# The head of a fused adaptive-norm block: conditioning vector, modulation columns and first fills rearranged

## The chip, the cores and the metric

One Trainium2 chip, all 8 of its cores, each with the same program on its own share of the batch. The metric is device time in microseconds of the slowest core; the time before is 356.5 us, median of three runs.

## The reference, cut to what matters

```
mod = (silu(c) @ wmod).reshape(16, 6, 1, 256)        # c: 16 x 256, wmod: 256 x 1536
sa, ca, ga, sb, cb, gb = mod[:, 0] ... mod[:, 5]
ga, gb = sign(ga)*max(|ga|, 0.25), sign(gb)*max(|gb|, 0.25)
h = layernorm(x) * (1 + ca) + sa                      # x: 16 x 1024 x 256
x = x + ga * attention(h, w_attn, b_attn, w_proj, b_proj)   # 16 heads of 16, causal
h = layernorm(x) * (1 + cb) + sb
x = x + gb * ffn(h)          # three products, operands rounded to fp4 in blocks of 16
```

A core has 2 of the 16 batch entries (B = 2), 1024 tokens each, 256 channels (CC = 2 chunks of 128), and all weights. The sums are fp32; a big product is made of three passes on operands split in a high and a low part.

## The kernel before, in words

Each engine has one queue in a fixed order. A head is written out at the start of each engine's function; after it `every_stage` issues stages in the order of the strings in `ORDER`, a letter a stage, the same for all cores. Engines meet by semaphores alone. PE is TensorE.

The head computes the modulation that the first layer norm needs, while x and the weights arrive by 13 DMAs that SP issues in one row without a wait: c, x for the first 512 tokens in two pieces, the first 512 columns of w_mod (`raw_cols`), biases, w_attn, the rest of x, the rest of w_mod, w_proj, w_gate, w_up. In this order of events:

- ACT takes tanh of c (L1250), then fills `kst` (L1254) with ones and `qst` (L1254) with zeros, 4096 columns each. `kst` and `qst` hold the keys and queries of the scores; the rows not filled here are written later by SP's `stack` transfers (L1036). ACT's stages follow: `ln1` (L1297), two `h_T` (L1305, L1311), two `qk` (L1320).
- DVE makes silu(c) (L1427, L1429), waits for PE's transpositions and copies them to `cond_T` (L1431). Its stages follow in the order `aNmiTTIaqq`: the statistics of the first layer norm (`ln1_stats`, L1553 to L1560), its share of the norm (`ln1`, L1476), `mod_cols` (L1436 to L1450), `split_attn` (L1462, L1464), two `h_T` (L1566), `split_v`, the next `ln1_stats`, two `qk` (L1572).
- POOL makes the identity and two clears, then waits for DVE's statistics and makes 1/std (`rstd`, L1146) and the offset.
- PE runs ten identity products (`keep_warm`, L1778, results unused), transposes silu(c) (L1787) into `psY`, waits for the copy, runs seven more identity products, waits for the columns of w_mod, and multiplies (L1797): the 128 x 128 pieces of w_mod are the weights, two columns of `cond_T` are streamed. Then two transpositions of biases (L1802), the stages `TTkkkqqVrVqqkss`: two `h_T` (L1841), three `warm` of four identity products each, `qk`, `qk` (L1855), `v`, a stage that is skipped in this pass, `v`, `qk`, `qk`, two `warm`, and the first `scores` (L1909), which wait for the stacks.

A fp32 product is two records in the trace, a transposition is one. In `mod_cols` DVE also copies a bias row (L1436), moves the products to `mod_cols` (L1439, L1440), the biases to `bias_cols` (L1443), spreads `cond_T` over 32 columns a chunk (`cond_wide`, L1446) for a later product (`mod_rows`, L1814, which streams the rest of w_mod, 256 columns at a time, in four column groups of the array), and clears `psY` (L1450), where the `values` products will sum. `stack` (SP) waits for the evictions of `qk` and for both fills (`places_cleared` 2).

The statements of the head that the change takes apart:

```
keep_warm(10)
pe.wait_ge(cond_made, 2)     # silu(c) ready; then 2 transpositions
pe.wait_ge(cond_made, 3)     # cond_T copied
keep_warm(7)
pe.wait_ge(loaded["mod_cols"], 16)
```

## Time and profile before

| | |
|---|---|
| three runs | 356.18, 356.5, 360.05 us |
| profiled execution | 355.5 us |
| its spans, core 0 to 7 | 350.3, 352.7, 351.9, 352.7, 353.8, 352.1, 352.3, 352.5 us |
| busy on the slowest core (4) | PE 331.1, DVE 257.8, ACT 256.4, POOL 199.4 us |
| granted clock of the cores | 0.990 to 0.997 |

### The profile page before, as it was taken

To read this page: it belongs to the slowest core of one execution; us is meant where nothing else is said; L and a number is where in the kernel's file an instruction comes from. 1 tells how busy PE (TensorE), PEld (TensorE's weight loads), DVE (VectorE), ACT (ScalarE), POOL (GpSimd) and SP (SyncE) were. 2 spreads that over 40 slices of the span, in tenths; PEclk is the share of its full clock that TensorE was granted. 3 is DMA by queue.
4 is the path that set the end of the run, shared out by engine and by line. 5 is a ranking of instruction groups with operands and counts; after the bars stand their busy time and mean duration, and the time that the engine had idled before them with its cause. 6 is when DMAs were issued, how large, how long until landed. Compare 5 with 4: busy or idle time off the path is not lost. (4 is left out here: it accounts for less than half of the span.)

```text
span 353.8 us, 8011 instructions; the slowest of 8 cores (350.3 to 353.8 us)
## 1 busy us (share of the span) xinstructions
PE 331.1 (94%) x2692; PEld 231.8 (66%) x2692; DVE 257.8 (73%) x530; ACT 256.4 (72%) x387; POOL 199.4 (56%) x326
## 2 busy tenths in 40 slices
PE   6997998799989999999999999999999999998893
PEld 6983543346445665666758776777776867997762
DVE  3825988778847594667739966897986898988570
ACT  9558999899997988876867878785758685343220
POOL 2032576333153618696798578768546857663620
PEclk9899999999999999999999999999999999999997
DMA  6988714326480130402713431002003000200002
GB/s 164 313 242 207 184 40 104 88 67 149 95 246 18 39 109 5 95 16 60 197 47 65 91 116 53 12 2 67 11 3 85 0 11 7 63 2 31 2 1 70
DMA packets 26177, 28.10 MB, mean 79 GB/s; under 512 B 8704, under 2 KB 17934, under 8 KB 26126
## 3 DMA queue, kind: packets, MB, share of 16 engines
q1 hardware_dynamic: 26126, 27.48, 30.0%
q8 instruction: 24, 0.39, 0.5%
q14 instruction: 27, 0.22, 0.2%
HBM read 10.30 MB, written 2.23 MB: 35 GB/s over the span
## 5 line engine op out<-in xcount | busy, mean ns | idle before, releaser
L1346 ACT ACTIVATE prob<-psS 128x1024 f32<-128x1024 f32 (+2 forms) x160 | 144.4, 947 | 19.2 <-PE psS L1909 15.4
L1158 POOL TENSOR_SCALAR_AFFINE_SELECT prob<-prob 128x128 f32<-128x128 f32 (+1 forms) x176 | 64.5, 395 | 43.4 <-ACT prob L1346 43.2
L1929 PE MATMUL psY<-prob,v_ones 128*17 128x256 f32 (+1 forms) x960 | 76.0, 425 | 2.5 <-POOL prob L1158 2.3
L1855 PE MATMUL psW<-wgu,xqT 128*128 128x352 f32 x384 | 70.5, 331 | 1.0 <-DVE dn_gated L1693 0.5
L1909 PE MATMUL psS<-qst,kst 64*128 64x256 f32 (+1 forms) x480 | 62.0, 352 | 5.7 <-ACT prob L1346 4.0
L1855 PEld LDWEIGHTS psW<-wgu,xqT 128*128 128x128 f32 x384 | 60.8, 188 | 6.6 <-issue 3.5
L1909 PEld LDWEIGHTS psS<-qst,kst 64*128 64x128 f32 x480 | 35.7, 184 | 42.5 <-ACT prob L1346 21.5
L1929 PEld LDWEIGHTS psY<-prob,v_ones 128*17 128x17 f32 x960 | 20.5, 96 | 35.0 <-issue 14.5
L1224 POOL TENSOR_TENSOR arena<-arena,h_scales 128x64 f32<-128x64 f32 (+1 forms) x30 | 27.7, 923 | 2.4
L881 DVE SCALAR_TENSOR_TENSOR arena<-arena,by_blocks 128x704 f32<-128x704 f32 (+1 forms) x30 | 28.1, 936 | 1.0
L1855 PE MATMUL psW<-wdown,hqT 128*128 128x256 f32 x204 | 27.1, 286 | 0.1
L1222 POOL TENSOR_TENSOR arena<-arena,h_step 128x704 f32<-128x704 f32 x15 | 23.0, 1534 | 6.4 <-DVE arena L891 6.1
L870 POOL TENSOR_TENSOR x_res<-x_res,dn_gated 128x256 f32<-128x256 f32 x15 | 11.5, 763 | 26.4 <-DVE dn_gated L1693 26.3
L1855 PEld LDWEIGHTS psW<-wdown,hqT 128*128 128x128 f32 x204 | 25.4, 191 | 1.3 <-issue 1.0
L1855 PE MATMUL psW<-hT,wqkv 128*128 128x512 f32 x96 | 25.8, 407 | 0.0
L891 DVE SCALAR_TENSOR_TENSOR arena<-step,arena 128x704 f32<-128x704 bf16 (+1 forms) x22 | 20.8, 943 | 6.7 <-ACT step L886 6.5
L876 DVE TENSOR_REDUCE by_blocks<-arena 128x44 f32<-128x704 f32 (+1 forms) x30 | 23.6, 788 | 1.7 <-DVE arena L1661 0.4
L886 ACT ACTIVATE step<-arena 128x704 bf16<-128x704 f32 (+1 forms) x22 | 16.7, 757 | 11.0 <-DVE arena L881 11.0
L1661 DVE TENSOR_TENSOR arena<-tanh_g,psW 128x352 f32<-128x352 f32 x32 | 16.4, 512 | 6.9 <-PE psW L1855 6.3
L1855 PEld LDWEIGHTS psW<-hT,wqkv 128*128 128x128 f32 x96 | 17.0, 189 | 5.3 <-issue 1.8
L1211 POOL TENSOR_SCALAR h_step<-step 128x704 bf16<-128x704 bf16 x15 | 13.5, 898 | 12.3 <-ACT step L886 11.5
L1778 PE MATMUL psS<-ident 128*128 128x128 f32 x122 | 18.3, 312 | 2.0 <-POOL ident L1117 1.7
(147 smaller groups left out, 512.3 us busy)
## 6 DMA issues: line engine op xcount, KB each, us to landing
kst<-parts_k SPq DMA_DIRECT2D x48, 128.0 KB, 2.8
qst<-parts_q SPq DMA_DIRECT2D x48, 128.0 KB, 2.6
x_res<-x SPq DMA_DIRECT2D x8, 256.0 KB, 3.2
out<-x_res SPq DMA_DIRECT2D x8, 256.0 KB, 2.2
x_norm<-x SPq DMA_DIRECT2D x3, 512.0 KB, 5.7
y_all<-y_raw SPq DMA_DIRECT2D x48, 32.0 KB, 2.0
y_all<-w_mod SPq DMA_DIRECT2D x1, 1024.0 KB, 13.0
rows<-mod_dram SPq DMA_DIRECT2D x4, 256.0 KB, 4.7
```

The source lines that it names most:

```text
L876: chain.add(nc.vector.tensor_reduce(amax, by_block(values), AX_X, ALU.max, apply_absolute_value=True)).done()
L881: chain.add(nc.vector.scalar_tensor_tensor(out=by_block(values), in0=by_block(values), scalar=1.0 / BELOW, in1=over_block(inv), op0=ALU.mu ...
L886: return nc.scalar.activation(dst, values, ACT.Abs, scale=TO_STEP)
L891: chain.add(nc.vector.scalar_tensor_tensor(out=values, in0=sizes, scalar=TO_STEP, in1=values, op0=ALU.max, op1=ALU.add))
L1158: ins = nc.gpsimd.affine_select(out=tile, in_=tile, compare_op=ALU.is_ge, fill=0.0, base=0, pattern=[[0, places], [1, P]], channel_multipl ...
L1222: done.add(nc.gpsimd.tensor_tensor(values, values, h_step[:, :], ALU.subtract)).done()
L1224: done.add(nc.gpsimd.tensor_tensor(by_block(dst), by_block(src), over_block(scale), ALU.mult))
L1346: nc.scalar.activation(weights(n, sg, g, kb, r), score_banks(n, sg, g, kb, r), ACT.Exp, scale=D ** -0.5).then_inc(exped, 1)
L1778: nc.tensor.matmul(psS[:, 2, 0:P], ident[:, :], ident[:, :], start=True, stop=True)
L1855: last = nc.tensor.matmul(out_ap, *((a, w) if weight_moves else (w, a)), start=(i == 0), stop=(i == len(todo) - 1))
L1909: last = nc.tensor.matmul(score_banks(n, sg, g, kb, r)[:, t, i * w:(i + 1) * w], kst[rows_of, g, m, kb * P:(kb + 1) * P], qst[rows_of, g, ...
L1929: last = nc.tensor.matmul(psY[j * M:j * M + D + 1, off:off + w], v_ones[:, kb, g * GH + j, :], weights(n, sg, g, kb, r)[:, t, i * w:(i + 1 ...
```

## The change

It does five things in the head, and nothing behind it. PE transposes silu(c) after three identity products instead of ten, and runs twelve between the transpositions and the product with w_mod instead of seven (15 in all, before 17). DVE copies the transposed vector straight into its spread form `cond_wide`; `cond_T` is gone. The product with the columns of w_mod has `cond_wide` (32 columns) as weights and streams w_mod 128 columns at a time, four column groups side by side; its result lies across partitions (`ps_col_rows`), so DVE copies it to SBUF (`col_rows`) and PE transposes it back into `ps_cols`. The clearing of `psY` moves from DVE's `mod_cols` to the start of its `split_v`. ACT fills the first half of `qst` in the head and the second half in a stage `fill` behind the two `h_T`; the stacks of queries of the upper two groups wait for it.

```diff
     "act": (
-        "nTTqqVVnrvssqvqssTssbTrvvssqyssbqssrVssbVsysssrwvsbwssysswsbrsssysswqssswnbsssqsTswTswrbsvvqsysV"
+        "nTTfqqVVnrvssqvqssTssbTrvvssqyssbqssrVssbVsysssrwvsbwssysswsbrsssysswqssswnbsssqsTswTswrbsvvqsysV"
...
+                + ([('act', 0, 'fill')] if ten == 0 and g >= NG // 2 else []) + know(*readers))
...
-        ps_cols = psY[:, 2 * CC * B:2 * CC * B + 2 * CC * B].rearrange("p (k c b) -> p k c b", k=2, c=CC)
+        ps_col_rows = psY[:, P:2 * P]
+        ps_cols = psY[:, 2 * P:3 * P].rearrange("p (k c r) -> p k c r", k=2, c=CC)[:, :, :, 0:B]
...
-                sp.wait_ge(places_cleared, 2)
+                sp.wait_ge(places_cleared, 3 if ten == 0 and g >= NG // 2 else 2)
...
+            def fill_places(dst, value):
+                many = dst.shape[1] * NM
+                nc.scalar.activation(dst.rearrange("p g m q -> p (g m) q"), ident[:, 0:1].unsqueeze(2).to_broadcast(
+                    [P, many, HALF]), ACT.Copy, scale=0.0, bias=value).then_inc(places_cleared, 1)
+
+            def fill(n):
+                fill_places(qst[:, NG // 2:NG, :, :], 0.0)
+
+            fill_places(kst[:, :, :, 0:HALF], 1.0)
+            fill_places(qst[:, 0:NG // 2, :, :], 0.0)
...
             dve.wait_ge(cond_multiplied, 1)
-            made.add(nc.vector.tensor_copy(cond_T[:, :, :].rearrange("p c b -> p (c b)"), ps_cond))
+            made.add(nc.vector.tensor_copy(
+                cond_wide[:, :, :].rearrange("p k (r b) -> p k r b", b=B),
+                ps_cond.rearrange("p (k b) -> p k b", b=B).unsqueeze(2).to_broadcast([P, CC, ROW_GROUP // B, B])))
...
                 dve.wait_ge(cond_multiplied, 2)
+                nc.vector.tensor_copy(col_rows, ps_col_rows).then_inc(cols_copied, 1)
+                dve.wait_ge(cond_multiplied, 3)
                 nc.vector.tensor_copy(mod_cols[:, 0, :, :], ps_cols[:, 0, :, :]).then_inc(cols_made, 1)
...
-                for ck in range(CC):
-                    copied = nc.vector.tensor_copy(cond_wide[:, ck, :].rearrange("p (r b) -> p r b", b=B),
-                                                   cond_T[:, ck, :].unsqueeze(1).to_broadcast([P, ROW_GROUP // B, B]))
-                copied.then_inc(cond_made, 1)
-                dve.wait_ge(cols_made, 2)
-                nc.vector.memset(psY[:, :], 0.0).then_inc(sums_cleared, 1)
...
             def split_v(n):
+                dve.wait_ge(cols_made, 2)
+                nc.vector.memset(psY[:, :], 0.0).then_inc(sums_cleared, 1)
                 split_pieces(CC, 2 * CC)
...
-            keep_warm(10)
+            keep_warm(3)
             pe.wait_ge(cond_made, 2)
...
             last.then_inc(cond_multiplied, 1)
+            keep_warm(12)
             pe.wait_ge(cond_made, 3)
-            keep_warm(7)
             pe.wait_ge(loaded["mod_cols"], 16)
-            for k in range(2):
-                for cc in range(CC):
-                    first = k * C + cc * P
-                    for ck in range(CC):
-                        last = nc.tensor.matmul(ps_cols[:, k, cc, :], raw_cols[:, ck, first:first + P],
-                                                cond_T[:, ck, :], start=(ck == 0), stop=(ck == CC - 1))
+            for ck in range(CC):
+                for group in range(2 * CC):
+                    last = nc.tensor.matmul(ps_col_rows[group * ROW_GROUP:(group + 1) * ROW_GROUP, :], cond_wide[:, ck, :],
+                                            raw_cols[:, ck, group * P:(group + 1) * P], start=(ck == 0), stop=(ck == CC - 1))
             last.then_inc(cond_multiplied, 1)
...
+            pe.wait_ge(cols_copied, 1)
+            nc.tensor.transpose(psY[:, 2 * P:3 * P], col_rows, ident[:, :]).then_inc(cond_multiplied, 1)
```

## Rows read from the trace of the kernel before

**Rows 1.** Page: its first line, busy time by engine, and the busy share of the DMA engines in 40 slices

```profile
span 353.8 us, 8011 instructions; the slowest of 8 cores (350.3 to 353.8 us)
...
PE 331.1 (94%) x2692; PEld 231.8 (66%) x2692; DVE 257.8 (73%) x530; ACT 256.4 (72%) x387; POOL 199.4 (56%) x326
...
DMA  6988714326480130402713431002003000200002
```

**Rows 2.** Timeline of core 4, PE: start, length, engine, line, work, records, idle before

```profile
1.74 4.05 PE L1778 MATMUL psS<-ident 128*128 128x128 f32 x20 [1.74 <-POOL ident L1117]
...
6.25 1.83 PE L1778 MATMUL psS<-ident 128*128 128x128 f32 x14 [0.26 <-DVE cond_T L1431]
8.95 1.95 PE L1797 MATMUL psY<-cond_T,prob 128*128 128x2 f32 x16 [0.87 <-DMA prob<-w_mod]
...
11.05 1.25 PE L1841 MATMUL psW<-ident,x_norm 128*128 128x128 f32 x8
12.09 4.36 PE L1778 MATMUL psS<-ident 128*128 128x128 f32 x24
16.20 3.05 PE L1855 MATMUL psW<-hT,wqkv 128*128 128x512 f32 x12
...
27.14 0.73 PE L1909 MATMUL psS<-qst,kst 64*128 64x512 f32 x4 [1.34 <-DMA qst<-parts_q]
27.81 1.07 PE L1814 MATMUL psW<-y_all,hq_odd 128*32 128x256 f32 x16
```

**Rows 3.** Stages of core 4: window, busy per engine (records), clock, DMA share, GB/s

```profile
12.00:13.00 1.00, 1.00 (x7) 1.00 (x6) 0.97 (x3) 0.97 (x2) 0.00 (x0) 0.50 0.96 303
```

**Rows 4.** Timeline of core 1, PE, as in Rows 2

```profile
10.07 3.41 PE L1797 MATMUL psY<-cond_T,prob 128*128 128x2 f32 x16
...
28.79 0.74 PE L1909 MATMUL psS<-qst,kst 64*128 64x512 f32 x4
```

**Rows 5.** Timeline of core 4, DVE

```profile
3.03 0.28 DVE L1429 TENSOR_SCALAR prob<-prob 2x256 f32<-2x256 f32 x1
6.03 0.16 DVE L1431 COPY cond_T<-psY 128x4 f32<-128x4 f32 x1 [2.72 <-PE psY L1787]
6.11 1.39 DVE L1553 BATCH_NORM_STATS2 stats<-x_norm 128x6 f32<-128x256 f32 x4
...
9.80 0.74 DVE L1476 TENSOR_SCALAR x_norm<-x_norm,rstd,offset 128x256 f32<-128x256 f32 x2 [1.49 <-POOL offset L1147]
...
10.94 0.16 DVE L1439 COPY mod_cols<-psY 128x4 f32<-128x4 f32 x1 [0.27 <-PE psY L1797]
...
11.24 0.26 DVE L1446 COPY hq_odd<-cond_T 128x32 f32<-128x32 f32 x2
11.61 0.48 DVE L1450 MEMSET psY<- 128x512 f32 x1
...
18.76 0.75 DVE L1572 SCALAR_TENSOR_TENSOR parts_k<-psW,bias_cols,parts_k 128x512 fp32r<-128x512 f32 x1
```

**Rows 6.** Timeline of core 4, POOL

```profile
8.46 1.02 POOL L1146 TENSOR_TENSOR rstd<-var_eps,power 128x4 f32<-128x4 f32 x1 [6.05 <-DVE var_eps L1560]
```

**Rows 7.** DMA issued from 2.1 to 2.4 us, core 4: KB, us to landing

```profile
prob<-w_mod SPq DMA_DIRECT2D x1, 512.0 KB, 6.7
x_norm<-x SPq DMA_DIRECT2D x1, 256.0 KB, 3.5
```

**Rows 8.** Timeline of core 4, ACT

```profile
5.96 3.60 ACT L1254 ACTIVATE qst<-ident 128x4096 fp32r<-128x4096 f32 x1
...
11.74 0.78 ACT L1305 ACTIVATE h_full<-psW,mod_cols 128x512 f32<-128x512 f32 x1 [0.85 <-PE psW L1841]
```

**Rows 9.** Timeline of core 0, ACT

```profile
16.85 0.69 ACT L1320 ACTIVATE parts_k<-psW,bias_cols 128x512 fp32r<-128x512 f32 x1 [1.76 <-PE psW L1855]
```

**Rows 10.** Timeline of core 0, DVE

```profile
11.28 0.14 DVE L1439 COPY mod_cols<-psY 128x4 f32<-128x4 f32 x1
...
19.35 0.75 DVE L1572 SCALAR_TENSOR_TENSOR parts_k<-psW,bias_cols,parts_k 128x512 fp32r<-128x512 f32 x1
```

More of the change, by code:

```diff
@@ L241, in make_plan @@
     add('dve', 0, 'mod_cols', (), [('dve', 0, 'ln1_stats', 0)])
+    add('act', 0, 'fill', ())
     add('dve', 0, 'split_attn', (), [('sp', 0, 'load_x', 0)])
@@ L305, in stacks_of @@
             add('sp', b, 'stack', (g, ten, hf), [('dve', b, 'qk', g // 2, ten, hf), ('pool', 0,
-                'late_consts')] + ([('pool', 0, 'late_places', g)] if hf else []) + know(*readers))
+                'late_consts')] + ([('pool', 0, 'late_places', g)] if hf else [])
+                + ([('act', 0, 'fill')] if ten == 0 and g >= NG // 2 else []) + know(*readers))
     def weights_prepared():
@@ L540, in adaln_block @@
         power = sb("power", [NT])
-        cond_T = sb("cond_T", [CC, B])
         mod_cols = sb("mod_cols", [2, CC, B])
@@ L616, in adaln_block @@
         row_mods = rows[:, 0:2, :]
+        col_rows = hq_odd[:, 1, :]
         cond_wide = hq_odd[:, 0, 0:CC * ROW_GROUP].rearrange("p (k m) -> p k m", k=CC)
@@ L638, in adaln_block @@
             sem(k) for k in ("consts_made", "cond_tanhed", "cond_made", "cond_multiplied", "bias_made"))
-        bias_multiplied, sums_cleared = sem("bias_multiplied"), sem("sums_cleared")
+        bias_multiplied, sums_cleared, cols_copied = sem("bias_multiplied"), sem("sums_cleared"), sem("cols_copied")
         cols_made, attn_hi, attn_lo, rows_made, outputs_cleared = (
@@ L693, in adaln_block @@
         ORDER = {use: i for i, use in enumerate(USES)}
-        SETUP = ("warm", "late_consts", "late_places", "split_attn", "split_v", "mod_cols", "mod_rows",
+        SETUP = ("warm", "late_consts", "late_places", "fill", "split_attn", "split_v", "mod_cols", "mod_rows",
                  "late_loads", "load_down", "store_rows", "w_scale", "w_abs", "w_round", "w_T", "w_fix", "check", "flag")
@@ L1251, in _ @@
             act.wait_ge(consts_made, IDENT)
-            for dst, value in ((kst[:, :, :, 0:HALF], 1.0), (qst[:, :, :, :], 0.0)):
-                dst = dst.rearrange("p g m q -> p (g m) q")
-                nc.scalar.activation(dst, ident[:, 0:1].unsqueeze(2).to_broadcast([P, NG * NM, HALF]), ACT.Copy,
-                                     scale=0.0, bias=value).then_inc(places_cleared, 1)
+            def fill_places(dst, value):
[6 more added lines that the diff above has]
+            fill_places(qst[:, 0:NG // 2, :, :], 0.0)
             def w_T(n, k):
@@ L1415, in _ @@
                       "v_spread": v_spread_, "scores": scores, "y_out": y_out_, "xq_T": xq_T,
-                      "gate": gate, "hq_T": hq_T}
+                      "gate": gate, "hq_T": hq_T, "fill": fill}
             every_stage(stages, "act")
@@ L1443, in mod_cols_ @@
                 nc.vector.tensor_copy(bias_cols[:, :, :], ps_bias_cols).then_inc(bias_made, 1)
-                dve.wait_ge(cond_made, 3)
-                for ck in range(CC):
-                    copied = nc.vector.tensor_copy(cond_wide[:, ck, :].rearrange("p (r b) -> p r b", b=B),
-                                                   cond_T[:, ck, :].unsqueeze(1).to_broadcast([P, ROW_GROUP // B, B]))
-                copied.then_inc(cond_made, 1)
-                dve.wait_ge(cols_made, 2)
-                nc.vector.memset(psY[:, :], 0.0).then_inc(sums_cleared, 1)
             def attn_pieces():
@@ L1803, in _ @@
             last.then_inc(bias_multiplied, 1)
+            pe.wait_ge(cols_copied, 1)
+            nc.tensor.transpose(psY[:, 2 * P:3 * P], col_rows, ident[:, :]).then_inc(cond_multiplied, 1)
             def mod_rows(n):
                 pe.wait_ge(bias_made, 2)
-                pe.wait_ge(cond_made, 4)
                 pe.wait_ge(loaded["mod_rows"], 16)
```

2 rows, old and new, of the table STAGES are left out of this document.

## The prediction

> **What bounds the kernel now.** I read the page first, then the timelines of the head on every core, then the other queues at the places where PE waits. The page [rows 1] says that PE is busy 94% of 353.8 us, and no other engine over 73%. Everything that the change touches lies before the first scores, which start at 27.14 us on core 4, the slowest core [rows 2]; the other 326.7 us of its span hold no changed instruction. So the gain is at most what the start of the scores moves, and the question is how much it moves and how much of that arrives at the end.
>
> In the head three chains run side by side. Chain A is PE's: ten identity products (20 records in 4.05 us, 0.20 us a record), the transpositions, seven more (14 records in 1.83 us, 0.13 a record), the product with w_mod's columns 8.95 to 10.90 with 0.87 us of waiting for w_mod ahead of it, the h_T transpositions at 11.05, twelve identity products 12.09 to 16.45, and qk at 16.20 [rows 2]. Chain B is the layer norm's: DVE has silu(c) at 3.31, then stands 2.72 us until PE has transposed it, because PE is at its tenth identity product; only then, at 6.11, does it start the statistics of x [rows 5]. POOL answers with 1/std from 8.46 [rows 6], the norm runs from 9.80 [rows 5], h_T on PE follows. Chain C is DVE's own, and it has no idle time from the copy to mod_cols at 10.94 to the first eviction of the low part of the keys at 18.76 [rows 5]; behind that come SP's stack transfers, and the scores wait for the last of them (1.34 us, a DMA) [rows 2]. Chain C is the one that sets the head: A and B only decide when it may start.
>
> **The clock of TensorE** matters here more than any instruction. Core 4's granted clock stands at 0.50 in the stage 12 to 13 us [rows 3], that is at 1.2 GHz, after PE had waited for w_mod and then run a product that streams two columns a record and eight transpositions; its 24 identity records took 4.36 us (0.18 a record) where the first quick ones took 0.13 [rows 2]. Core 1 shows the other accident: its product with w_mod takes 3.41 us and starts 1.1 us late, and its scores start at 28.79, 1.65 us after core 4's [rows 4]. Yet core 1's span is 352.7 us, 1.1 us shorter than core 4's (the table). So a delay in the head doesn't arrive whole, or other differences of a few us hide it: across all eight cores of this profile a line through start of scores against span has a slope near 0.4, with much scatter.
>
> **The change, part by part.**
>
> *Three products, then the transpositions.* Three of ten products of 0.40 us end at 1.74 + 1.2 = 2.95; silu(c) is there at 3.31 [rows 2, 5]. PE transposes about 3.4 to 3.75, and DVE copies by 3.95. That releases the statistics: they need x. Of x's first 512 tokens the later piece was issued in the window 2.1 to 2.4 or just before it (its issue runs from 1.7) and took 3.5 us, so it lands at 5.2 [rows 7]. The first statistic can start at 4.1 and the third at 5.2, so the group that began at 6.11 and let POOL start at 8.46 now ends near 6.5. POOL's 1/std moves from 8.46 to 6.65, and the norm from 9.80 to 8.0, minus 1.8 us. It is no longer what h_T waits for.
>
> *The fill of qst in two pieces* keeps that open. Whole, it holds ACT from 5.96 to 9.56 [rows 8], 1.5 us past the point where the norm could start. Half of it is 1.8 us, so ACT is free at 7.85, and the norm is done by 9.1. The other 1.8 us come back behind the second h_T. On core 0, which had no clock accident there, ACT stands idle 1.76 us ahead of its first qk eviction [rows 9]; 1.8 us in 1.76 us costs nothing to 0.1 us, and it costs more only if qk comes earlier than h_T does. The stacks of the upper groups of queries, which now wait for it, come after four other stacks. I take 0.
>
> *Twelve products* start at 3.8. At 0.13 a record they end at 7.0, at 0.20 at 8.6, at core 1's rate (3.41 us for 16 records of another kind is 0.21) at 8.9. w_mod lands at 2.2 + 6.7 = 8.9 [rows 7]. They are hidden behind it in all these cases.
>
> *The product with w_mod* is 16 records as before, but in column groups. No row shows it with 128 columns. Above it is bounded by the same form with 256 columns, 16 records in 1.07 us [rows 2]; below by half of that, 0.53. The weights to be loaded are the same as in that row and their number doesn't halve, so I take 0.9. The old form took 1.95 [rows 2]: minus 1.05 us.
>
> *The way back* is new: a DVE copy of 128 x 128 out of PSUM, a transposition, two hand-overs. The copy lies between 0.16 us for 4 columns and 0.48 us for clearing 512 [rows 5]; I take 0.3. The transposition lies between the 0.13 us at which the h_T records follow each other (8 in 1.25) and a full product's 0.40 [rows 2]; with the hand-overs 0.35. So 0.65 us (0.4 to 1.1) are added, and they are on the chain. The two bias transpositions run during the copy.
>
> The page TensorEngine Tiling of the Trainium skill, in its Key Properties, says that changing the tiling mode drains TensorE. That speaks against this part, which changes it twice. The row bears on it so: in the old kernel PE goes from the scores into the column groups of L1814 at 27.81 with no idle time shown [rows 2]. By the rule the sum would be some tenths of a us smaller (0.9 - 0.3 at the end); by the row it stays. The rest goes by the row.
>
> Together: products 8.95 to 9.85, copy and way back to 10.5, mod_cols copied at 10.55 instead of 10.94, minus 0.4 us. h_T on PE starts at 10.4 instead of 11.05, and ACT's first eviction of it, at 11.74 before [rows 8], at 11.1.
>
> *DVE's order.* The two spreading copies (0.26 us, with the gap behind them 0.37 [rows 5]) leave chain C, since the first copy now makes the spread form while DVE is idle. Clearing psY (0.48 us [rows 5]) moves behind split_attn and h_T; it stays in chain C, so it is worth nothing for the end of the chain, only 0.4 us for split_attn, which qk's first product needs. The values products that need psY clean come after the scores, at 33 us: cover is ample.
>
> Sum for chain C on core 4: 0.4 + 0.37 = 0.75 us, L1572 at 18.0 instead of 18.76. For core 0: mod_cols was at 11.28 and L1572 at 19.35 [rows 10], because its statistics started later; the new chain starts at the same 10.5, so it gains 0.8 + 0.37 and some of the wait for the bias, 1.2 to 1.4 us. For core 1 it is over 3 us if its clock has risen. PE follows: h_T 10.4, twelve identity products in 2.8 us at full clock (24 x 0.12), qk near 14 instead of 16.20, so that PE is not what the scores wait for.
>
> *The stacks* follow L1572 by 0.75 to 1 us. But the DMA engines are busy 60 to 90% through the first slices of the span [rows 1] and 96% in the stage of [rows 3], with w_gate and w_up still arriving, and an earlier stack shares them. I count a quarter of the gain as lost there: scores on core 4 at 26.3 to 26.6, on the others 1 us or more earlier than before.
>
> *To the end.* Behind the scores every queue is in a fixed order and the DMA share falls under 50% in most slices [rows 1], which speaks for a rigid shift, factor 1; the cores' scatter says 0.4. The slowest core's head moves by about 1.2 us (core 4's own 0.75 plus its clock drop that I expect gone, minus the DMA share); times 0.7 this is 0.9 us. The profiled execution would be 355.5 - 0.9 = 354.6. It lies 1.0 us under the median of the runs, so the median becomes 356.5 - 0.9 = **355.6 us**.
>
> **The rivals.** *Swallowed.* The gain is taken by the DMA queue: core 4 waits 1.34 us for a DMA at 27.14 [rows 2], and the bytes ahead of it are the same. For: the busy share. Against: SP issues a stack when its eviction is done, so an earlier eviction is also an earlier place among the bytes. Time 356.5.
>
> *All of it arrives.* Every core's chain C starts at 10.5 whatever its clock, the late cores gain 1.5 to 3 us, and the shift is rigid. Time 356.5 - 2.3 = 354.2. For it: the new product streams 128 columns a record where the old one streamed two, so PE does more between 9 and 12 us, just before the place where the clock fell. Against: core 4, not core 1, sets the time.
>
> *The clock stays low.* This one ends slower. PE now pauses from 2.95 to 3.4 and then transposes two narrow blocks, at a time when before it ran identity products without a break. If the clock then rises only late, all that follows costs more: the products with w_mod 0.9 x 3.41/1.95 = 1.6, copy and transposition 0.8, twelve identity products 24 x 0.24 = 5.7 instead of 4.4, so the mod_cols copy comes at 11.5 to 12 and qk at 18 to 19 instead of 16.20. The price is 2 to 3 us of head on the slowest core, times 0.7 some 1.7: 358.2. It decides from the point where the clock is still at 1.2 GHz at about 14 us on a core. For it: core 1 did about that [rows 4]. Against: the twelve products that follow the pause run without a break, 3 to 5 us, where before there were seven. The Trainium skill (TensorE: Matmul & The Clock Gate, What's actually happening) says the same in general: the slow clock is the default and activity releases it. By that rule the moved pause favours this rival, and the wider stream favours the one before.
>
> *The change doesn't do what it says*: statistics not earlier because x lands later than 5.2. Then the norm moves less than 1.8 us; with landing up to 6.5 nothing changes, as h_T is set by mod_cols. It has no price of its own.
>
> **How the numbers follow.** Forecast 355.6 (355.2 to 356.1) 0.45; swallowed, 356.5, 0.25; all of it, 354.2, 0.15; clock low, 358.2, 0.15. The range takes in the cases of both sides except the outer half of the last: 353.9 to 358.0. One per cent, about what a measurement of this kernel can tell from no change, is 3.6 us: under 352.9 or over 360.1. Only the far end of the third case (full shift with core 1's 3 us) and the far end of the fourth reach that: 0.06 and 0.04, and 0.90 between.
>
> **What would show it.** Statistics (L1553 before) starting at 4 to 4.5 us, all four done by 6.3; the norm at 8.0; the product with w_mod lasting under 1.1 us and starting at 8.9 at once after the landing; mod_cols at 10.5; the low part of the keys at 18.0 on every core with a full clock; no 0.50 in the granted clock between 11 and 15 us; ACT's fill ending before its first qk eviction; scores near 26.4 on core 4. I am wrong if the chain C of some core starts after 11 us (clock), if the scores start as before with chain C earlier (DMA), or if the scores start earlier and the span doesn't shrink: then the head is not worth its time in the span.

## The result, and the profile after

The changed kernel takes 355.06 us, median of 18 runs (352.81 to 355.99); the kernel before took 356.15 us in the 18 runs beside it (355.12 to 362.52). The ratio is 0.9967, 95% interval 0.9951 to 0.9983: faster by 0.3%, some 1.1 us, and under the 1% bound. All ratios here leave out the runs in which a die was slowed down, while the medians include them; so a median and a ratio need not agree to the last digit, and in one kernel (after_ffn_behind_g1) they are 6 us apart. The spans of the profiled execution are 348.3, 349.2, 352.7, 349.9, 352.1, 348.1, 352.3 and 349.7 us, on the mean of the cores 2.0 us under those of before.

The page after, its first line and the busy times. It answers to [rows 1] and looks the same: no share moved by more than one point.

```profile
span 352.7 us, 8006 instructions; the slowest of 8 cores (348.1 to 352.7 us)
...
PE 330.7 (94%) x2689; PEld 230.0 (65%) x2689; DVE 257.4 (73%) x529; ACT 256.6 (73%) x388; POOL 200.9 (57%) x326
```

The head on PE, core 4 (start, length, engine, line, work, records, idle time before). It answers to [rows 2].

```profile
1.74 1.65 PE L1787 MATMUL psS<-ident 128*128 128x128 f32 x6 [1.74 <-POOL ident L1120]
3.37 0.37 PE L1796 MATMUL psY<-ident,prob 2*128 2x2 f32 x2
3.67 4.94 PE L1787 MATMUL psS<-ident 128*128 128x128 f32 x24
9.08 0.64 PE L1804 MATMUL psY<-prob,hq_odd 128*32 128x128 f32 x16 [0.48 <-DMA prob<-w_mod]
9.66 0.29 PE L1809 MATMUL psS<-ident,prob 8*128 8x8 f32 x2
10.13 0.33 PE L1812 MATMUL psY<-ident,hq_odd 128*128 128x128 f32 x1 [0.19 <-DVE hq_odd L1451]
10.30 1.04 PE L1849 MATMUL psW<-ident,x_norm 128*128 128x128 f32 x8
11.17 2.84 PE L1787 MATMUL psS<-ident 128*128 128x128 f32 x24
13.77 3.38 PE L1863 MATMUL psW<-hT,wqkv 128*128 128x512 f32 x12
...
27.92 0.88 PE L1917 MATMUL psS<-qst,kst 64*128 64x512 f32 x4 [2.80 <-DMA qst<-parts_q]
```

And on DVE, core 4, which answers to [rows 5]:

```profile
3.77 0.23 DVE L1441 COPY hq_odd<-psY 128x64 f32<-128x64 f32 x1 [0.46 <-PE psY L1796]
4.03 0.75 DVE L1562 BATCH_NORM_STATS2 stats<-x_norm 128x6 f32<-128x256 f32 x2
5.41 0.75 DVE L1562 BATCH_NORM_STATS2 stats<-x_norm 128x6 f32<-128x256 f32 x2 [0.63 <-DMA x_norm<-x]
...
9.78 0.29 DVE L1451 COPY hq_odd<-psY 128x128 f32<-128x128 f32 x1 [0.45 <-PE psY L1804]
10.50 0.16 DVE L1453 COPY mod_cols<-psY 128x4 f32<-128x4 f32 x1 [0.42 <-PE psY L1812]
...
11.54 0.43 DVE L1469 CAST wqkv<-x_res 128x512 fp32r<-128x512 f32 x1 [0.73 <-DMA x_res<-w_attn]
...
15.07 0.48 DVE L1478 MEMSET psY<- 128x512 f32 x1
...
18.89 0.74 DVE L1581 SCALAR_TENSOR_TENSOR parts_k<-psW,bias_cols,parts_k 128x512 fp32r<-128x512 f32 x1
```

Read both from the top. Three products, the transpositions at 3.37, twelve products to 8.6, hidden by the load of w_mod: PE waits 0.48 us for it. The product with w_mod takes 0.64 us instead of 1.95, and the two bias transpositions (L1809) follow it at 9.66 with no idle time. The copy back (0.29), the transposition and the hand-overs take 0.8 us from the end of the product, and mod_cols is copied at 10.50 instead of 10.94. h_T starts at 10.30 instead of 11.05, and the twelve identity products behind it take 2.84 us instead of 4.36: no 0.50 of the clock stands there any more. The statistics start at 4.03, wait 0.63 us for the second piece of x, and the norm follows.

Then the two surprises. First, `split_attn` (L1469) stands 0.73 us for w_attn, which in the kernel before had landed on every core by the time DVE came. It starts 0.46 us earlier than before (11.54 for 12.00), the clearing of psY (0.48 us) now lies behind it, and so the low part of the keys comes at 18.89, not earlier than the 18.76 of before. Second, the scores start at 27.92, **later** than the 27.14 of before, after 2.80 us of waiting for the stack of queries.

ACT, core 4, answers to [rows 8, 9]: half a fill takes 1.90 us, the second half ends at 15.5, and ACT still stands 0.28 us ahead of its first qk eviction.

```profile
13.61 1.90 ACT L1258 ACTIVATE qst<-ident 128x2048 fp32r<-128x2048 f32 x1
15.78 0.69 ACT L1330 ACTIVATE parts_k<-psW,bias_cols 128x512 fp32r<-128x512 f32 x1 [0.28 <-PE psW L1863]
```

Core 1 answers to [rows 4]. Its scores start at 25.04 instead of 28.79, the earliest of the eight cores:

```profile
9.06 0.65 PE L1804 MATMUL psY<-prob,hq_odd 128*32 128x128 f32 x16 [1.60 <-DMA prob<-w_mod]
...
25.04 0.73 PE L1917 MATMUL psS<-qst,kst 64*128 64x512 f32 x4
```

Core 4 during and after the wait: windows of it (busy time and records of PE, PEld, DVE, ACT, POOL; granted clock; DMA share; GB/s). PE stood almost idle from 25 to 28, and then its clock was granted at 0.50, 1.2 GHz. Part of what the head won on the clock comes back here: a stretch of 1.2 GHz that starts between 27 and 37 us stands on 11 of 24 cores with the new head, against 6 of 32 with the old one.

```profile
25.00:28.00 3.00, 0.20 (x4) 0.08 (x2) 0.00 (x0) 0.00 (x0) 0.00 (x0) 1.00 0.93 239
29.00:31.00 2.00, 2.00 (x18) 0.89 (x11) 0.00 (x0) 2.00 (x4) 0.91 (x4) 0.50 0.90 200
```

Means in us over all cores of four profiles with the old head (before, before_again, before_one_less, before_one_more) and three with the new one (after, after_again, after_one_more); the last column is the latest core of all. The times of single cores scatter by 1 to 3:

| | mod_cols copied | qk on PE | low part of keys | scores | latest scores |
|---|---|---|---|---|---|
| old head, 4 profiles, 32 cores | 11.55 | 16.12 | 19.55 | 26.50 | 29.27 |
| new head, 3 profiles, 24 cores | 10.68 | 13.95 | 19.10 | 26.30 | 28.31 |

0.87 us are won at mod_cols, 2.2 at qk, 0.45 at the keys, 0.2 at the scores. With this scatter the 0.45 is known to about 0.16 us and the 0.2 to about 0.25 (standard errors, the cores taken as independent), so the last could be nothing or half a us. A head that gives 0.2 us can't by itself be 2.0 us of mean span. So I looked at the other end of the trace, at the instructions that the change doesn't touch. The last tile on DVE, core 0, before and after:

```profile
332.82 0.89 DVE L876 TENSOR_REDUCE by_blocks<-arena 128x44 f32<-128x704 f32 x1 [0.44 <-DVE arena L1661]
333.75 0.64 DVE L878 TENSOR_SCALAR h_scales<-by_blocks 128x44 f32<-128x44 f32 x1
...
345.88 0.42 DVE L1693 SCALAR_TENSOR_TENSOR dn_gated<-psW,rows 128x256 f32<-128x256 f32 x1 [4.49 <-PE psW L1989]
```

```profile
332.27 0.89 DVE L879 TENSOR_REDUCE by_blocks<-arena 128x44 f32<-128x704 f32 x1
333.19 0.29 DVE L881 TENSOR_SCALAR h_scales<-by_blocks 128x44 f32<-128x44 f32 x1
...
344.69 0.42 DVE L1702 SCALAR_TENSOR_TENSOR dn_gated<-psW,rows 128x256 f32<-128x256 f32 x1 [4.08 <-PE psW L1997]
```

The reduction of the same tile starts 0.44 us after its predecessor before, at once after; the small L878 (now L881) takes 0.64 us against 0.29 on the same 128 x 44 elements. And the last `dn_gated` starts 1.02 us after PE's last records have ended before (341.84 + 3.02), 0.04 us after it in the changed kernel (341.63 + 3.02):

```profile
341.84 3.02 PE L1989 MATMUL psW<-x_norm,hq_odd 128*128 128x256 f32 x12 [0.68 <-ACT hq_odd L1395]
```

```profile
341.63 3.02 PE L1997 MATMUL psW<-x_norm,hq_odd 128*128 128x256 f32 x12 [0.68 <-ACT hq_odd L1405]
```

What DVE does meanwhile is in the chain of waits of before, core 0 (start, length, what). L1762 is the branch around a rarely needed second pass; behind the taken branch stand 3.62 us of "issue", time in which DVE waits for nothing that the profile shows. They end 0.92 us after PE's last record:

```profile
342.08 0.07 DVEq L1762
342.15 3.62 issue
345.78 0.05 DVEq L672
```

The Trainium skill (Runtime: NRT & Kernel Launch, Instruction fetch mechanics) says that a taken branch whose target is not in the two pages at hand forces a fetch of the target page before the engine goes on. The trace fits that: DVE stands 2.8 to 4.5 us behind this branch on every core of every profile, with packets of the instruction queues beside it. Where the target of the branch lies, no view shows. In the changed kernel the stall is there too, but the branch ends 3.3 us ahead of the end of PE's last product instead of 2.65 (means of the cores), and the stall is shorter, 3.0 us against 3.6 on the mean; so it ends under PE's work. These two places together are the tail's difference, and the change to DVE's program ahead of them is one instruction fewer: 723 recorded DVE instructions before, waits included, and 722 after.

There is a third place, in between, that the change doesn't touch either. From the ACT instruction that starts at 252 us in the kernel before to the one at 298 us it takes 45.4 to 45.7 us (means of eight cores) in the seven profiles with the whole new head, whatever DVE's count, and 46.0 to 46.3 in the seven others, after_late_turn among them. In it POOL waits for the load of the next x, 1.1 to 1.5 us on the mean in the first group and 1.9 to 2.0 in the second. POOL on core 0, before and after:

```profile
271.63 1.79 POOL L1168 TENSOR_TENSOR x_res<-x_res,rows 128x512 f32<-128x512 f32 x1 [2.19 <-DMA x_res<-x]
```

```profile
271.11 1.28 POOL L1171 TENSOR_TENSOR x_res<-x_res,rows 128x512 f32<-128x512 f32 x1 [1.05 <-DMA x_res<-x]
```

Why this load comes earlier against the rest, no run here shows. From before to after, the mean gain is 0.1 us at the scores, 0.5 at 252 us, 1.1 at 298 us and at PE's last record, and 2.1 at DVE's last addition; from before_again to after_again it is 0.0, 0.1, 0.6, 0.5 and 1.2.

### The profile page after: what moved, and what is told of

Read it like the earlier page. It is cut to its first block and busy times, and to the rows that moved or that the text cites. A ratio compares the mean times of both kernels' runs of the same rounds, so it can differ in the third digit from the quotient of the medians.

```text
span 352.7 us, 8006 instructions; the slowest of 8 cores (348.1 to 352.7 us)
## 1 busy us (share of the span) xinstructions
PE 330.7 (94%) x2689; PEld 230.0 (65%) x2689; DVE 257.4 (73%) x529; ACT 256.6 (73%) x388; POOL 200.9 (57%) x326
## 3 DMA queue, kind: packets, MB, share of 16 engines
HBM read 10.30 MB, written 2.23 MB: 36 GB/s over the span
## 5 line engine op out<-in xcount | busy, mean ns | idle before, releaser
L1227 POOL TENSOR_TENSOR arena<-arena,h_scales 128x64 f32<-128x64 f32 (+1 forms) x30 | 27.7, 925 | 2.4
L884 DVE SCALAR_TENSOR_TENSOR arena<-arena,by_blocks 128x704 f32<-128x704 f32 (+1 forms) x30 | 27.4, 914 | 1.0
L873 POOL TENSOR_TENSOR x_res<-x_res,dn_gated 128x256 f32<-128x256 f32 x15 | 11.5, 765 | 25.8 <-DVE dn_gated L1702 25.7
L1863 PEld LDWEIGHTS psW<-wdown,hqT 128*128 128x128 f32 x204 | 24.9, 188 | 1.3 <-issue 1.0
L1214 POOL TENSOR_SCALAR h_step<-step 128x704 bf16<-128x704 bf16 x15 | 14.5, 969 | 11.0 <-ACT step L889 10.3
```

Source lines behind the costliest of these rows:

```text
L884: chain.add(nc.vector.scalar_tensor_tensor(out=by_block(values), in0=by_block(values), scalar=1.0 / BELOW, in1=over_block(inv), op0=ALU.mu ...
L1227: done.add(nc.gpsimd.tensor_tensor(by_block(dst), by_block(src), over_block(scale), ALU.mult))
L1863: last = nc.tensor.matmul(out_ap, *((a, w) if weight_moves else (w, a)), start=(i == 0), stop=(i == len(todo) - 1))
```

## The experiments

Times are medians; ratios are to the runs of the kernel before beside them, with the 95% interval; a point is a hundredth of such a ratio, 3.6 us. Kernels that were run together share these: 356.45 us for after_again, the two turns and after_delayed; 356.51 for the three with moved loads and before_again; 356.05 for the last four.

| kernel | us | ratio | DVE instructions | scores, mean and latest |
|---|---|---|---|---|
| changed (first result) | 355.06 | 0.9967 [0.9951, 0.9983] | 722 | 26.4, 27.9 |
| after_again | 354.93 | 0.9945 [0.9921, 0.9968] | 722 | 26.3, 28.3 |
| after_late_turn | 355.15 | 0.9963 [0.9946, 0.9980] | 722 | 26.3, 27.4 |
| before_early_turn | 355.57 | 0.9977 [0.9961, 0.9993] | 723 | 26.4, 27.8 |
| after_delayed | 355.95 | 0.9995 [0.9978, 1.0013] | 723 | 26.7, 27.3 |
| after_ffn_behind_g0 | 359.87 | 1.0111 [1.0084, 1.0137] | 722 | 24.9, 25.5 |
| before_ffn_behind_g0 | 361.84 | 1.0169 [1.0134, 1.0205] | 723 | 26.2, 28.8 |
| after_ffn_behind_g1 | 368.61 | 1.0174 [1.0128, 1.0220] | 722 | 25.1, 25.8 |
| before_again | 355.19 (one run) | | 723 | 26.3, 26.6 |
| before_one_less | 354.39 | 0.9968 [0.9936, 0.9999] | 722 | 26.6, 29.3 |
| after_one_more | 355.25 | 0.9979 [0.9963, 0.9995] | 723 | 26.2, 27.1 |
| before_one_more | 355.45 | 0.9993 [0.9970, 1.0016] | 724 | 26.6, 28.8 |
| after_wattn_first | 355.59 | 0.9982 [0.9966, 0.9997] | 722 | 27.3, 28.1 |

### The changed and the former kernel once more

No edit in either.

> The changed kernel once more, for a second profile of eight cores and as the yardstick of the runs beside it. Theory D (the DMA queue sets the start of the first scores): scores again wait for qst's stack on most cores and start between 25 and 28 us, though the low part of the keys is made at 18.5 to 19.5 us on all of them; time 355.1 +- 0.5 us, ratio to the kernel before near 0.997. Theory C (chain C sets it): the spread of the scores' start is no larger than that of the low part of the keys, 1 us.

> The kernel before once more, one look, for a second profile of eight cores. Theory 3: again at least one core whose clock rises late, with its product with w_mod starting after 10 us or lasting over 3 us, and its scores starting after 28 us.

Theory D's picture came: the low part of the keys at 18.98 to 19.60 us on all cores, the scores at 25.19 to 28.31. In the second profile of the kernel before three cores start their product with w_mod at 10.07 to 10.08, but on none does it last over 3 us, and the scores start at 25.98 to 26.61. So theory 3's expectation missed here. But the late core is no rare accident of the old head: in four of its five profiles (before, before_ffn_behind_g0, before_one_less, before_one_more) exactly one core starts the product with w_mod at 10.07, takes 3.41 us for it and starts its scores at 28.8 to 29.3, and in none of the eight profiles with the wide stream does a core do so. In none of the four is it the core with the longest span.

### The early transposition, taken out and put in alone

```diff
 # after_late_turn, against the changed kernel
-            keep_warm(3)
+            keep_warm(10)
             pe.wait_ge(cond_made, 2)
...
-            keep_warm(12)
             pe.wait_ge(cond_made, 3)
+            keep_warm(7)
```

> The changed kernel with the condition's transpositions behind ten identity products again and seven behind them; all else as changed. Theory 1 (the early transposition is what gains): the statistics start at 6.1 to 6.8 us again, the norm ends at 10.9 to 11.5, h_T starts a us later than in the changed kernel, time back to 356.2. Theory 2 (the early transposition only brings the norm below the product with w_mod, and what is won later is lost at the DMA queue): scores start as in the changed kernel within 0.5 us, time 355.1 to 355.5.

```diff
 # before_early_turn, against the kernel before: the same lines, the other way
-            keep_warm(10)
+            keep_warm(3)
...
+            keep_warm(12)
             pe.wait_ge(cond_made, 3)
-            keep_warm(7)
```

> The kernel before with one part of the change, three identity products ahead of the condition's transpositions and twelve behind them. It still streams two columns for each piece of w_mod, fills qst whole and clears psY early. Theory 1: the statistics start at 4 us, but ACT is held until 9.6 by its fill, so the norm moves only from 9.8-10.5 to 9.6; mod_cols at 11.0 or later where the clock is slow; gain at most 0.5 us. Theory 3 (the gain of the change is that no core has a late rise of the clock any more): no core's scores start after 28 us, and the time is 355.3.

Taking the early transposition out of the changed kernel moves the statistics to 6.5 us and mod_cols to 11.69 on the mean, both as in the kernel before, and still the scores start at 26.3 and the time is 355.15: theory 2, as far as the slowest core tells. The span averaged over all cores and the runs of the ratio is 351.4 us, 0.6 more than the changed kernel's, and this kernel lacks the gain between 252 and 298 us. Putting it alone into the kernel before brings the statistics to 4.1, but mod_cols only to 11.27, the keys to 19.34 and the scores to 26.4: again 0.2 us at the keys for 2.4 at the statistics. No core's scores start after 28 us and the time is near theory 3's 355.3, but that theory's condition fails, as the clock shows next.

The clock can be counted over all profiles, as the cores on which a stretch of 1.2 GHz starts between 10 and 18 us. With the whole old head it is 12 of 32, with the whole new one 0 of 24. With the wide stream alone (after_late_turn) it is 2 of 8, with the early transposition alone (before_early_turn) 5 of 8, and two of these had it for 6.8 us and started their scores at 27.7. So the clock stayed up on every core only with both parts in (and not even then where PE has to wait longer, see w_attn below); eight cores don't tell whether either alone changes the 12 of 32.

### The chain lengthened

```diff
 # after_delayed, against the changed kernel
             def split_attn(n):
+                nc.vector.memset(wgu[0][:, :, 0:1024].bitcast(F32), 0.0)
                 split_pieces(0, CC)
```

The cleared columns are written later by their proper owner.

> The changed kernel with one clearing of 2048 unused columns (about 1.9 us of DVE) put in front of split_attn, so that DVE's chain up to the low part of the keys ends 1.9 us later, less the 0.7 us for which it waits for w_attn, so 1.2 or more. Theory C (the head's chain arrives at the end): time up by 0.8 to 1.9 us against the changed kernel. Theory D (the DMA queue hides it): scores start less than 0.6 us later and the time moves by under 0.5 us.

DVE of core 4:

```profile
10.95 1.76 DVE L1474 MEMSET wgu<- 128x2048 f32 x1 [0.38 <-issue]
12.63 0.37 DVE L1469 CAST wqkv<-x_res 128x512 fp32r<-128x512 f32 x1
...
19.92 0.74 DVE L1582 SCALAR_TENSOR_TENSOR parts_k<-psW,bias_cols,parts_k 128x512 fp32r<-128x512 f32 x1
```

The clearing takes 1.76 us, w_attn is there behind it, and the keys come at 20.21 us on the mean, 1.1 later than in the changed kernel; the scores at 26.67, 0.4 later. Against after_one_more, which has the same number of DVE instructions, the ratio is up by 0.16 points, 0.6 us, but the two intervals overlap. The mean span of the cores over the same runs says it more surely: 352.93 us against 352.07, 0.9 more with a standard error of 0.2. So of the 1.1 us on chain C half or more arrives at the end: theory D alone, under 0.5 us, doesn't hold. Against the changed kernel itself it is 1.0 to 1.8 us, and this larger figure misled me until the tail was found: the added instruction also restored the tail of before.

### The loads of the weights behind the stacks

```diff
 # against the changed kernel, and the same against the kernel before:
 # late_loads ends behind b_proj; a stage ffn_loads of SP issues w_gate and w_up
-        "ooLssrsswrssss...
 # behind_g0
+        "ooLssrFsswrssss...
 # behind_g1
+        "ooLssrsswFrssss...
```

> The changed kernel with the loads of w_gate and w_up (1.4 MB) issued behind the first pair of stacks instead of ahead of them. Theory D: the first stack of queries then lands within 3 us of its issue, SP is no longer held at 12 to 16 us, scores start at 24 to 24.6 us when PE gets to them; if the start of the scores is worth its time, 1.5 us or more faster than the changed kernel; if the next stacks wait behind the same loads, the gain is taken back there. Theory C: scores start as before, no gain.

> The same move of the loads in the kernel before. If the DMA queue is what kept the change small, the step from this kernel to the changed one with the same move is larger than 1.1 us (theory D: 1.5 to 2). Otherwise it is again 1.1 or less.

> The changed kernel with the loads of w_gate and w_up behind both pairs of stacks and w_down. Scores of both group pairs find their stacks landed early; w_gate lands at 33 us or later, where DVE's first w_scale (before at 31.8 us) needs it. Theory D: scores at 24.0 to 24.6 us; a stall of DVE of 2 to 4 us at w_scale, which costs little or something, as DVE has slack; time 353 to 356.

PE and then ACT of after_ffn_behind_g0, core 4:

```profile
24.99 0.73 PE L1920 MATMUL psS<-qst,kst 64*128 64x512 f32 x4
...
36.05 1.12 PE L1852 MATMUL psW<-ident,x_norm 128*128 128x128 f32 x4 [7.94 <-DVE parts_k L1584]
```

```profile
25.59 1.94 ACT L1359 ACTIVATE prob<-psS 128x1024 f32<-128x1024 f32 x2 [1.31 <-PE psS L1920]
34.52 0.69 ACT L1333 ACTIVATE parts_k<-psW,bias_cols 128x512 fp32r<-128x512 f32 x1 [6.99 <-DMA kst<-parts_k]
```

The first half is what theory D says: with the loads out of the way the scores start at 24.99, when PE comes to them, and at 24.9 on the mean instead of 26.4. The second half is the price: the stacks of the next pair wait behind the 1.4 MB instead, the next eviction of keys needs their source buffer back, and ACT stands 6.99 us for that DMA. The time is up by 4 to 6 us. A part of this may be the clock: all eight cores of both kernels with this move have 6.8 to 10.2 us at 1.2 GHz in a stretch that begins between 30 and 35 us (core 4 of the changed one, from 31 to 42 us: PE busy for 5.95 of 11 us, 0.53 granted), against one core in before and four in after, with 3.4 us each. Behind both pairs of stacks it is DVE that waits, for w_up, 9.43 us long on core 4 and 6.68 on core 0, and the loss is larger still (1.0174 against 1.0111). DVE of after_ffn_behind_g1, core 4:

```profile
39.57 0.69 DVE L880 TENSOR_REDUCE by_blocks<-arena 128x32 f32<-128x512 f32 x1 [9.43 <-DMA arena<-w_up]
```

So of the three places tried for these loads, the one before the change is the best: what a later place takes from the wait of the scores, it gives back with more at the next reader. The step from the old to the new head is 0.58 points here, 2 us, against 0.33 to 0.55 with the loads in place. Theory D had it larger; with five and six runs that isn't shown, and the tail, which changes here too, is part of the step.

### One DVE instruction more or less

```diff
 # before_one_less, against the kernel before
-                for ck in range(CC):
-                    copied = nc.vector.tensor_copy(cond_wide[:, ck, :]..., cond_T[:, ck, :]...)
-                copied.then_inc(cond_made, 1)
+                nc.vector.tensor_copy(cond_wide[:, :, :]..., cond_T[:, :, :]...).then_inc(cond_made, 1)
 # after_one_more, against the changed kernel
                 nc.vector.tensor_copy(col_rows, ps_col_rows).then_inc(cols_copied, 1)
+                nc.vector.memset(wgu[0][:, 0, 0:4].bitcast(F32), 0.0)
 # before_one_more, against the kernel before
+                nc.vector.memset(wgu[0][:, 0, 0:4].bitcast(F32), 0.0)
                 dve.wait_ge(loaded["biases"], 2 * 16)
```

> The kernel before, with the two copies that spread cond_T written as one, so that DVE's program is one instruction shorter, as it is in the changed kernel; nothing else differs, and the head gains 0.1 us at most. Theory F (DVE's fetch of its program at two places of the tail moved with that one instruction, and this is most of the measured gain): the reduction L876 of the last tile starts at once, L878 takes 0.29 us instead of 0.64, the last DVE addition starts 0.9 us after the last PE record instead of 1.6 to 1.9, and the time falls by 0.7 to 1.1 us, to about 355.4. Theory H (the gain of the change is its head): time 356.3, ratio 0.999 or more.

> The changed kernel with one more DVE instruction, a clearing of four unused columns, at a place where DVE waits for PE (between the copy of the columns' rows and the copies to mod_cols). The head keeps its times within 0.1 us. Theory F: the tail is again that of the kernel before (L878's 0.64 us, last addition 1.6 to 1.9 us after PE's last record), time 355.8 to 356.2, ratio 0.998 to 1.000. Theory H: time as the changed kernel, ratio 0.9945 to 0.997.

> The kernel before with one DVE instruction more, a clearing of four unused columns ahead of the bias copy. If theory F is about where the instructions lie and not how many there are, this moves the two slow places to the neighbouring instructions: time within 0.5 us of the kernel before, either way; a loss or gain of 1 us would say that every single instruction counts.

DVE at the last tile, core 4: before_one_less, then after_one_more, then before_one_more.

```profile
334.21 0.89 DVE L876 TENSOR_REDUCE by_blocks<-arena 128x44 f32<-128x704 f32 x1
335.13 0.30 DVE L878 TENSOR_SCALAR h_scales<-by_blocks 128x44 f32<-128x44 f32 x1
...
346.63 0.42 DVE L1692 SCALAR_TENSOR_TENSOR dn_gated<-psW,rows 128x256 f32<-128x256 f32 x1 [4.08 <-PE psW L1988]
```

```profile
334.09 0.89 DVE L879 TENSOR_REDUCE by_blocks<-arena 128x44 f32<-128x704 f32 x1 [0.44 <-DVE arena L1671]
335.01 0.65 DVE L881 TENSOR_SCALAR h_scales<-by_blocks 128x44 f32<-128x44 f32 x1
...
346.93 0.42 DVE L1703 SCALAR_TENSOR_TENSOR dn_gated<-psW,rows 128x256 f32<-128x256 f32 x1 [4.27 <-PE psW L1998]
```

```profile
336.88 0.89 DVE L876 TENSOR_REDUCE by_blocks<-arena 128x44 f32<-128x704 f32 x1
337.80 0.31 DVE L878 TENSOR_SCALAR h_scales<-by_blocks 128x44 f32<-128x44 f32 x1
...
349.41 0.42 DVE L1694 SCALAR_TENSOR_TENSOR dn_gated<-psW,rows 128x256 f32<-128x256 f32 x1 [4.19 <-PE psW L1990]
```

The tail follows the count and not the head. In every profile with 723 instructions, whatever its head (before, before_again, before_early_turn, before_ffn_behind_g0, after_delayed, after_one_more), the reduction waits 0.44 us and the small instruction takes 0.62 to 0.65; in every one with 722 or 724 it is 0.09 and 0.29 to 0.33. The last addition starts, on the mean of a profile's cores, 1.64 to 1.96 us after PE's last record has started with 723, 0.88 to 0.95 with 722 or 724. That is 0.7 to 1.0 us at the very end, where nothing is left to hide it.

In the time it seems to be there too: one instruction less gives the kernel before a ratio of 0.9968, the whole result of the change, with a head that does nothing else; one more takes the changed kernel from 0.9945 or 0.9967 to 0.9979. The intervals are wide (the first rests on 7 runs) and overlap. The spans averaged over the eight cores, in the same runs, scatter less:

| kernel | DVE instructions | mean span, us (standard error) |
|---|---|---|
| before, in 65 runs beside the others | 723 | 352.6 (0.1) |
| before_one_less | 722 | 350.9 (0.4) |
| before_one_more | 724 | 351.9 (0.2) |
| after and after_again | 722 | 350.8 (0.1) |
| after_one_more | 723 | 352.1 (0.1) |

The one instruction is worth 1.6 us with the old head and 1.3 with the new one; what is left for all the rest of the change, with 723 on both sides, is 0.5. The time, though, is that of the slowest core, and there the same comparison of means gives 1.4 and 0.4 for the instruction and 0.8 for the rest, with standard errors of 0.5, 0.3 and 0.3. On the other side before_one_more, with the good tail and 0.9993, doesn't fit well: it gains 0.6 us of mean span where before_one_less gains 1.6, and its profile is 0.9 us late from the middle on (at 120 us), on the mean of its cores. Two of them, 0 and 1, had a granted clock of 0.81 from 25 to 40 us, which no edit here explains; so had cores 0 to 3 of before_one_less and of after_wattn_first. Core 0 of before_one_more (columns as in the windows above):

```profile
26.00:40.00 14.00, 13.27 (x97) 6.38 (x96) 9.79 (x19) 12.86 (x21) 5.70 (x16) 0.81 0.84 215
```

So: that the tail goes with the count, and not with the head, is shown by the rows; its size in the median, 0.4 to 1.1 us, only roughly, and its cause, the fetch of the program, is inferred.

### w_attn ahead of the biases

```diff
 # after_wattn_first, against the changed kernel: in load_x
                 sp.dma_start(raw_cols, mod[:, :, 0:2 * C]).then_inc(loaded["mod_cols"], 16)
+                sp.dma_start(raw_attn, w_attn.rearrange("(k p) n -> p k n", p=P)).then_inc(loaded["wattn"], 16)
                 sp.dma_start(bias_rows[0:3 * CC, 0, :], ...
...
-                sp.dma_start(raw_attn, w_attn.rearrange("(k p) n -> p k n", p=P)).then_inc(loaded["wattn"], 16)
```

> The changed kernel with the load of w_attn issued ahead of the two bias loads. DVE's program is the same length, so the tail stays that of the changed kernel. split_attn's wait for w_attn (0.73 us on core 4) goes, the low part of the keys is made at 18.3 instead of 18.9. Theory C (the chain arrives): faster than the changed kernel by 0.3 to 0.6 us, 354.5. Theory D (the first stack of queries waits in the DMA queue anyway): scores start as in the changed kernel, 355.0.

DVE, core 4:

```profile
12.26 0.22 DVE L1448 COPY prob<-prob 8x128 f32<-8x128 f32 x1 [2.14 <-DMA prob<-b_proj]
...
13.35 0.16 DVE L1453 COPY mod_cols<-psY 128x4 f32<-128x4 f32 x1 [0.68 <-PE psY L1812]
...
13.58 0.42 DVE L1469 CAST wqkv<-x_res 128x512 fp32r<-128x512 f32 x1
```

Both theories missed. The wait of split_attn is gone (13.58 follows 13.50 at once), but the bias loads, 4 KB behind 768 KB, now land at 12.2, DVE copies them ahead of the columns, and mod_cols is at 12.72 us on the mean instead of 10.68; on six of eight cores the clock fell between 10 and 18 us, behind PE's wait of 2.4 us for that copy. The keys come 1.7 us later on the mean and the scores 0.9 us; the ratio is 0.15 to 0.37 points up, within the intervals, and the mean span of the cores is up by 0.5 us (351.3 against 350.8).

No version that I tried beats the changed kernel beyond its interval.

## Why the prediction was right or wrong

The forecast was 355.6, 0.9 us down; measured were 1.1 us down. The sign and the size hold, but not by the sum that I made: two of its steps failed, and a third, that nothing behind the scores can gain, was false.

**Right.** The early transposition: statistics at 4.03 and 5.41 for 4.1 and 5.2 forecast, norm at 8.46 for 8.0. The column groups: 0.64 us for 0.9, within 0.53 to 1.07. The way back: 0.8 from the product's end for 0.65, within 0.4 to 1.1. mod_cols at 10.50 for 10.55, h_T at 10.30 for 10.4. No idle time behind the product in column groups, as the row from the kernel before had it (ahead of it PE waited for w_mod anyway). The fill hidden with 0.28 us to spare. The full clock from 11 to 15 us. The late core gone.

**Wrong: "Sum for chain C ... L1572 at 18.0".** Measured 18.9, on all cores 18.6 to 19.5. I took DVE's chain as bound by itself because it had no idle time before, and didn't ask what each of its instructions would wait for if it came a us sooner. split_attn waits for w_attn. Its landing could be read in the DMA view of the kernel before: 7.7 us after the issue at 3.41, so at 11.1, where the sum has DVE ready at 10.8. In the changed kernel it took 8.1 us, to 11.5, and these 0.73 us are nearly all of the 0.9 missed. In the kernel before DVE came to it later, behind the clearing of psY and with mod_cols 0.4 to 0.9 us later, and that covered it.

**Wrong: "I count a quarter of the gain as lost there".** Of what reached the keys on the mean, 0.45 us, 0.2 shows at the scores, which with this scatter can be all lost or nothing lost. On core 4 nothing reached the keys (18.89 for 18.76), and its scores came 0.8 us later than before, at 27.92 for 26.3 to 26.6, after 2.80 us of waiting for the DMA instead of 1.34. This was the rival "swallowed", to which I gave 0.25. Its mechanism is there: on six of eight cores of the changed kernel the scores wait for qst's stack, on three of eight before, and moving 1.4 MB out of the way made them start on time. That the time fell all the same is in large part the next point.

**Missing: the tail.** I wrote that the other 326.7 us "hold no changed instruction", and that "the gain is at most what the start of the scores moves". They hold no changed instruction, but changed places of instructions. 0.7 to 1.0 us of the gain of the profiled executions arise in their last ten, and another 0.5 to 0.6 between 252 and 298 us. That my 0.9 agrees with the measured 1.1 is luck: the head as I priced it was 1.2 us times a factor of 0.7, and the profiles show 0.2 us at the scores. The factor had no firm ground either: the slope through the eight cores is 0.34 when worked out again, not "near 0.4", and it rests on one profile.

**The clock rival** ("the clock stays low") didn't come in any profile of the changed kernel, but before_early_turn has it: with the early pause and the old product, two cores had 6.8 us of 1.2 GHz and scores at 27.7, 1.3 us later than the mean of the eight.

**Open.** How much of the median is the head. after_one_more has the new head and the old tail: 0.9979, 0.75 us, interval 0.2 to 1.3. before_early_turn, with part of the head and the old tail, 0.9977. The mean start of the scores says 0.2 us, the mean span of the cores with the count held 0.5, the slowest core 0.8. The late core of the old head isn't it as far as the profiles tell, as it was the slowest core in none of them; the gain between 252 and 298 us fits in size, and its cause is not known.

## What to carry to other kernels

When a chain moves forward, list for each of its instructions the landing of the load that it reads, also of those that never waited: a chain without idle time is bound by its own work only up to the next landing. Before a small gain is put down to an edit, compare the two traces from the end as well as from the start, with the instructions aligned, and run a control that changes only the number of instructions on the engine that ends last. Price the whole queue, not the transfer: moving 1.4 MB behind one stack put 7 us in front of the next.

## What the runs showed of the hardware

- One DVE instruction more or less, some 320 us ahead, moves a stall of 0.35 us (0.44 against 0.09) and a lengthening of 0.35 us (0.64 against 0.29) onto or off an untouched instruction pair: on it with 723 instructions, off it with 722 or 724. It was the same on all eight cores of each of 14 profiles. That it is the fetch of the program is inferred from its dependence on the count alone.
- Behind a taken branch DVE stood 2.8 to 4.5 us (3.62 on core 0 before) with nothing to wait for: 3.0 to 3.2 on the mean of the cores with 722 or 724 instructions, 3.4 to 3.7 with 723. Where PE's last products cover that, it is free; where the branch comes 0.6 us later against them, 0.7 to 1.0 us of it show.
- PE's clock fell to 1.2 GHz for 3.4 us on core 4, from 28.4 on, after 2.8 us without work (25.1 to 27.9). In the head it fell on 12 of 32 cores with the old head, 5 of 8 and 2 of 8 with half the change, 0 of 24 with all of it, and 6 of 8 with all of it and 2.4 us of waiting (after_wattn_first). And in three of the profiles it stood at 0.81 for 15.1 us on two to four cores of one die (PE busy for 13.27 of 14 us on one of them).
- Sixteen records of 128 columns in column groups took 0.64 us, against 1.07 with 256 columns: neither half nor the same.
